# One group's LayerNorm rows transposed by DMA instead of by TensorE, with a new order of work, new PSUM banks and fewer stand-in matmuls

## The edit

The normalised rows of group 2 go another way. ScalarE casts them to float16 in rows (`x1_h`), GpSimd takes the remainder (`x1_l`), and SyncE issues four DMA transposes, one for each of two tiles and two parts, straight into `x1T_h` and `x1T_l` in SBUF. The four TensorE transposes, the cast from PSUM and VectorE's subtraction of this group are gone. The lists of all four compute engines have another order, the banks are given out anew, the bank waits with them, low parts of `h` are divided anew between GpSimd (8, now 4) and VectorE (4, now 8), and `keep_warm` runs 8 matmuls, not 12.

```diff
+DMA_TURNED = (2,)
+X_ORDER = tuple(g for g in range(NG) if g not in DMA_TURNED)
-X1_BANKS = (6, 3, 2, 3)
+X1_BANKS = (1, 3, None, 1)
-H_LO_POOL = [1, 0, 3, 4, 8, 9, 10, 11]
-H_LO_DVE = [2, 5, 7, 6]
+H_LO_POOL = [0, 5, 9, 11]
+H_LO_DVE = [2, 1, 3, 4, 6, 8, 7, 10]
...
+            def turn(g, src, dst, ready, done):
+                i = DMA_TURNED.index(g)
+                sp.wait_ge(ready[i], 1)
+                for t in range(TT):
+                    sp.dma_start_transpose(out=dst[:, g, :, t * P:(t + 1) * P], in_=src[:, i, t, :]).then_inc(done[g], 16)
+            for g in DMA_TURNED:
+                turn(g, x1_h, x1T_h, x1_hi, x1T_hi)
+                turn(g, x1_l, x1T_l, x1_lo, x1T_lo)
...
+            def wait_x1T(part, g):
+                pe.wait_ge(part[g], 16 * TT if g in DMA_TURNED else 1)
...
             keep_warm(7, 5)
             first_xT_part(0)
+            keep_warm(7, 1)
+            first_xT_part(1)
             keep_warm(7, 2)
-            first_xT_part(1)
-            keep_warm(7, 5)
...
             stage_d_gate(3)
             pe.wait_ge(p_ready, 3)
+            stage_c(2)
+            pe.wait_ge(num_ready, 4)
+            stage_d_gate(4)
+            stage_d_gate(5)
+            pe.wait_ge(h_ready, 2)
             stage_d_up(3)
-            pe.wait_ge(num_ready, 4)
-            stage_d_up(4)
-            pe.wait_ge(silgate_ready, 4)
-            stage_d_gate(4)
+            stage_e_high(1)
             pe.wait_ge(h_ready, 3)
-            stage_c(2)
-            pe.wait_ge(h_ready, 4)
-            stage_d_gate(5)
...
-            stage_x(2)
...
             stage_c(3)
+            stage_e_low(3)
+            stage_e_low(5)
+            stage_e_high(5)
             stage_e_high(4)
-            stage_e_high(5)
-            pe.wait_ge(x1T_hi, 3)
-            pe.wait_ge(x1T_lo, 3)
+            pe.wait_ge(s2_ready, 1)
             stage_d_gate(6)
...
+            def x1_hi_part(g):
+                act.wait_ge(x1_ready, g + 1)
+                i = DMA_TURNED.index(g)
+                nc.scalar.copy(x1_h[:, i], x_in[:, g * TT:(g + 1) * TT, :]).then_inc(x1_hi[i], 1)
...
+            layer_norm1(2)
+            x1_hi_part(2)
             silu_g(3)
-            layer_norm1(2)
...
-            x1T_hi_part(2)
...
+            def x1_lo_part(g):
+                i = DMA_TURNED.index(g)
+                pool.wait_ge(x1_hi[i], 1)
+                nc.gpsimd.tensor_sub(x1_l[:, i], x_in[:, g * TT:(g + 1) * TT, :], x1_h[:, i]).then_inc(x1_lo[i], 1)
...
             rstd1_rows(2)
             minus_mean_rstd1(2)
+            x1_lo_part(2)
             p_lo_part(3)
```

More of the change, by code:

```diff
@@ L35 @@
 LAST = NG - 1
[L39 to L47, removed]
-X1_BANKS = (6, 3, 2, 3)
[L49 to L54, removed]
-H_LO_POOL = [1, 0, 3, 4, 8, 9, 10, 11]
-H_LO_DVE = [2, 5, 7, 6]
+XT_BANKS = (3, 0)
+QK_BANKS = (6, 5, 0, 4, 1, 7, 2, 6)
+V_BANKS = (7, 5, 1, 0)
+W_BANKS = (2, 3, 7, 4)
+KV_BANKS = (1, 5, 3, 5)
+TQ_BANKS = (6, 0, 5, 6)
+G_BANKS = (4, 7, 1, 4)
+U_BANKS = (3, 3, 2, 5)
+O_BANKS = (0, 7, 2, 3)
+X1_BANKS = (1, 3, None, 1)
+GATE_BANKS = (2, 3, 7, 1, 6, 3, 7, 2, 3, 4, 3, 2)
+UP_BANKS = (5, 0, 4, 0, 6, 2, 4, 6, 0, 7, 1, 6)
+F_BANKS = (7, 5, 5)
+LAST_F_BANKS = (1, 4)
+F_CLOSED_HIGH, F_CLOSED_LOW = (4,), (1, 7)
+H_LO_POOL = [0, 5, 9, 11]
+H_LO_DVE = [2, 1, 3, 4, 6, 8, 7, 10]
 def post_ln_layer_kernel(nc, x, x_t, w_qkv_t, w_swiglu_t, w_out_t, w_gate_t, w_up_t, w_down_t, out):
@@ L130, in post_ln_layer_kernel @@
         nmr1 = sb("nmr1", [P, NT])
+        x1_h = sb("x1_h", [P, len(DMA_TURNED), TT, D], FP16)
+        x1_l = sb("x1_l", [P, len(DMA_TURNED), TT, D], FP16)
         x1T_h = sb("x1T_h", [P, NG, KC, GT], FP16)
@@ L195, in post_ln_layer_kernel @@
         x1_ready = sem("x1_ready")
-        x1T_filled, x1T_hi, x1T_lo = sem("x1T_filled"), sem("x1T_hi"), sem("x1T_lo")
+        x1T_filled = sem("x1T_filled")
+        x1T_hi = [sem(f"x1T_hi{g}") for g in range(NG)]
+        x1T_lo = [sem(f"x1T_lo{g}") for g in range(NG)]
+        x1_hi = [sem(f"x1_hi{g}") for g in DMA_TURNED]
+        x1_lo = [sem(f"x1_lo{g}") for g in DMA_TURNED]
         gate_filled, up_filled = sem("gate_filled"), sem("up_filled")
@@ L411, in stage_d @@
                 g, jp = k // JP, k % JP
-                pe.wait_ge(x1T_hi, g + 1)
+                wait_x1T(x1T_hi, g)
                 for i in range(2):
@@ L417, in stage_d @@
                         mm(dst, w[:, c, cols], x1T_h[:, g, c, :], start=(c == 0), stop=False)
-                    pe.wait_ge(x1T_lo, g + 1)
+                    wait_x1T(x1T_lo, g)
                     for c in range(KC):
@@ L469, in last_residual2 @@
                 pe.wait_ge(const_step, CONSTS)
-                pe.wait_ge(x1T_hi, NG)
-                pe.wait_ge(x1T_lo, NG)
+                wait_x1T(x1T_hi, LAST)
+                wait_x1T(x1T_lo, LAST)
                 for part in (x1T_h, x1T_l):
@@ L489, in _ @@
             first_xT_part(0)
+            keep_warm(7, 1)
+            first_xT_part(1)
             keep_warm(7, 2)
-            first_xT_part(1)
-            keep_warm(7, 5)
-            pe.wait_ge(first_xT_hi, 1)
-            pe.wait_ge(first_xT_lo, 1)
             first_qk(0, 0)
             first_qk(0, 1)
-            pe.wait_ge(first_xT_hi, 2)
-            pe.wait_ge(first_xT_lo, 2)
             first_qk(1, 0)
@@ L503, in _ @@
             stage_t_w(0)
+            stage_t_kv(0)
             stage_qk(1, 1)
+            pe.wait_ge(ssqk_ready, 1)
+            stage_t_q(0)
+            pe.wait_ge(cumkv_done, 2)
+            stage_qk(2, 0)
             pe.wait_ge(ssqk_ready, 2)
-            pe.wait_ge(tq_ready, 2)
-            stage_t_kv(0)
+            stage_v(1)
+            stage_qk(2, 1)
             pe.wait_ge(cumw_done, 2)
[L509 to L512, removed]
@@ L513, in _ @@
-            stage_v(1)
             stage_qk(3, 0)
-            pe.wait_ge(ssqk_ready, 3)
-            pe.wait_ge(tq_ready, 3)
             stage_t_w(1)
-            pe.wait_ge(ssqk_ready, 4)
-            pe.wait_ge(tq_ready, 4)
+            pe.wait_ge(num_ready, 1)
             stage_qk(3, 1)
             stage_t_kv(1)
-            pe.wait_ge(num_ready, 1)
+            pe.wait_ge(ssqk_ready, 3)
+            stage_t_q(1)
+            pe.wait_ge(ssqk_ready, 4)
+            pe.wait_ge(cumw_done, 4)
@@ L523, in _ @@
             stage_b_first(0)
-            pe.wait_ge(cumw_done, 4)
-            stage_t_q(1)
             stage_b_gate(0)
             stage_b_up(0)
+            pe.wait_ge(ssqk_ready, 5)
+            pe.wait_ge(tq_ready, 5)
+            pe.wait_ge(w_ready, 5)
+            stage_v(2)
             pe.wait_ge(cumkv_done, 4)
-            stage_v(2)
-            pe.wait_ge(p_ready, 1)
-            stage_v(3)
+            stage_t_q(2)
+            pe.wait_ge(ssqk_ready, 6)
+            stage_t_w(2)
@@ L532, in _ @@
             pe.wait_ge(num_ready, 2)
             stage_c(0)
[L534 to L542, removed]
+            pe.wait_ge(silg_ready, 1)
+            stage_t_w(3)
+            pe.wait_ge(cumw_done, 6)
+            pe.wait_ge(p_ready, 1)
@@ L543, in _ @@
             stage_b_first(1)
+            pe.wait_ge(ssqk_ready, 8)
+            stage_t_q(3)
             stage_b_gate(1)
             stage_b_up(1)
-            stage_t_kv(3)
+            pe.wait_ge(s1_ready, 1)
+            stage_v(3)
+            pe.wait_ge(p_ready, 2)
+            stage_t_kv(2)
+            stage_x(0)
             pe.wait_ge(silg_ready, 2)
-            stage_t_w(3)
+            stage_c(1)
+            stage_d_gate(0)
             pe.wait_ge(cumkv_done, 6)
-            stage_t_q(3)
@@ L551, in _ @@
[L551 to L556, removed]
+            stage_d_gate(1)
+            pe.wait_ge(s1_ready, 2)
+            stage_d_gate(2)
             pe.wait_ge(num_ready, 3)
             stage_d_up(0)
-            pe.wait_ge(s1_ready, 2)
-            stage_d_gate(1)
+            pe.wait_ge(kv_ready, 8)
+            stage_d_up(1)
             pe.wait_ge(silgate_ready, 1)
-            stage_d_up(1)
@@ L563, in _ @@
-            stage_d_up(2)
[L564 to L574, removed]
+            stage_b_first(2)
+            pe.wait_ge(h_ready, 1)
+            stage_t_kv(3)
+            stage_b_gate(2)
+            stage_b_up(2)
@@ L575, in _ @@
+            pe.wait_ge(silgate_ready, 2)
+            stage_x(1)
+            pe.wait_ge(silgate_ready, 3)
+            stage_e_high(0)
+            pe.wait_ge(cumw_done, 8)
+            stage_d_up(2)
             stage_e_low(0)
-            stage_e_low(1)
             pe.wait_ge(silg_ready, 3)
@@ L589, in _ @@
             pe.wait_ge(cumkv_done, 8)
             stage_b_first(3)
-            stage_e_high(2)
+            pe.wait_ge(silgate_ready, 5)
+            stage_d_up(4)
             stage_b_gate(3)
             stage_b_up(3)
+            pe.wait_ge(s1_ready, 3)
+            stage_d_up(5)
+            stage_e_high(2)
             stage_e_low(2)
-            pe.wait_ge(silg_ready, 4)
+            pe.wait_ge(p_ready, 4)
```

(227 more changed lines are left out.)

## What the kernel has to compute

```python
def attn(x):                        # x [8, 1024, 256], weights of 256 channels
    q, k, v = split(rms_norm(x) @ w_qkv.T)
    q, k = rms_norm(q), rms_norm(k)
    w = exp(k)
    y = sigmoid(q) * cumsum(w * v, axis=1) / (cumsum(w, axis=1) + 1e-6)
    u, g = split(y @ w_swiglu.T)
    return x + (u * silu(g)) @ w_out.T

def ffn(x):                         # 768 hidden channels, int weights / 127
    return (silu(x @ wg.T) * (x @ wu.T)) @ wd.T

x = layernorm(x + attn(x))
out = layernorm(x + ffn(x))
```

## Where the time went without the edit

| | |
|---|---|
| time, median of 3 runs | 88.31 us (88.07 to 88.35) |
| the profiled execution: its time, its span | 88.97 us, 86.9 us (core 4) |
| busy: PE, DVE, ACT, POOL | 77.2, 64.0, 54.6, 52.1 us |
| TensorE waits the profile names | `wk` L705 1.4, `zeros` L852 1.2, `p_l` L1206 0.9, `qkv_hi` L653 0.7, `y_l` L1202 0.4 us |
| stand-in matmuls L274 | 12, mean 568 ns |
| the chain that ended last | PE 47%, POOL 19%, DMA 11%, ACT 6%, issue 6%, SPq 4%, DVE 3% |
| a 256 KB load or store on the SP queue, issue to landing | `out<-s` 2.6 us, `qkv_st` 5.5 us, `xT_in` 9.2 us |

### Its profile

The page is one execution under the profiler, slowest core; times in us unless marked ns, Lnnn a source line. Parts: engine busy times, 40 slices in busy tenths (PEclk is TensorE's granted clock), DMA queues, the critical chain, the costliest instruction groups (busy, mean ns, idle before and its releaser), DMA issues.

```text
span 86.9 us, 1769 instructions; the slowest of 8 cores (84.7 to 86.9 us)
## 1 busy us (share of the span) xinstructions
PE 77.2 (89%) x612; PEld 60.7 (70%) x612; DVE 64.0 (74%) x118; ACT 54.6 (63%) x130; POOL 52.1 (60%) x87
## 2 busy tenths in 40 slices
PE   4996993999998989997999999999999999999700
PEld 1441462647576969795888988988988988989500
DVE  1016913999999799999999999495984964836850
ACT  5146438999986997882249805817882796852040
POOL 5105185778998896818368907693786140695640
PEclk9999999999999999999999999999999999999995
DMA  1998999880009300000680000000003003000015
GB/s 21 133 270 184 214 248 363 154 154 15 0 8 127 54 0 8 8 0 0 68 113 0 0 8 0 0 0 0 0 8 121 0 0 121 0 8 0 0 57 185
DMA packets 5464, 5.74 MB, mean 66 GB/s; under 512 B 336, under 2 KB 4944, under 8 KB 5456
## 3 DMA queue, kind: packets, MB, share of 16 engines
q1 hardware_dynamic: 3984, 4.33, 18.7%
q0 software_dynamic: 1328, 1.18, 10.3%
q10 hardware_dynamic: 144, 0.13, 0.4%
HBM read 5.77 MB, written 1.05 MB: 78 GB/s over the span
## 4 chain that ended last, share of the span: by engine, by line
PE 47%; POOL 19%; DMA 11%; ACT 6%; issue 6%; SPq 4%; DVE 3%; POOLq 1%; ACTq 0%
PE ps L420 12%; PE ps L417 12%; DMA xT_in<-x_t 11%; PE ps L447 9%; POOL y L1198 4%; PE ps L362 3%; POOL rqk L1191 3%; POOL y_l L1202 3%; POOL p_l L1206 3%; PE ps L356 3%; PE ps L357 3%; PE ps L401 2%; POOL rx L1181 2%; ACT junk_x L678 2%; PE ps L334 2%
## 5 line engine op out<-in xcount | busy, mean ns | idle before, releaser
L928 DVE RECIPROCAL rec<-cum_w 128x256 f32<-128x256 f32 x8 | 13.9, 1736 | 0.0
L1210 POOL TENSOR_TENSOR h_l<-h,h_h 128x512 f16<-128x512 f32 x8 | 9.5, 1199 | 5.4 <-ACT h_h L741 5.4
L979 DVE SCALAR_TENSOR_TENSOR h<-ps,h 128x512 f32<-128x512 f32 x12 | 7.9, 670 | 3.7 <-ACT h L737 1.8
L737 ACT ACTIVATE h<-ps 128x512 f32<-128x512 f32 x12 | 7.0, 592 | 5.1 <-PE ps L420 5.0
L1198 POOL TENSOR_TENSOR y<-y,rec 128x256 f32<-128x256 f32 x8 | 6.7, 839 | 4.8 <-DVE y L934 3.1
L741 ACT CAST h_h<-h 128x512 f16<-128x512 f32 x12 | 7.3, 616 | 3.5 <-DVE h L979 3.5
L417 PE MATMUL ps<-x1T_h,gate_w 128*128 128x256 f16 x48 | 9.2, 273 | 0.0
L420 PE MATMUL ps<-x1T_l,gate_w 128*128 128x256 f16 x48 | 9.2, 273 | 0.0
L417 PE MATMUL ps<-x1T_h,up_w 128*128 128x256 f16 x48 | 9.2, 273 | 0.0
L420 PE MATMUL ps<-x1T_l,up_w 128*128 128x256 f16 x48 | 9.2, 273 | 0.0
L357 PE MATMUL ps<-y_h,swi_lo 128*128 128x256 f16 x32 | 7.6, 272 | 0.0
(11 more groups left out here) (125 smaller groups left out, 222.5 us busy)
## 6 DMA issues: line engine op xcount, KB each, us to landing
qkv_st<-w_qkv_t SPq DMA_DIRECT2D x3, 256.0 KB, 5.5
xT_in<-x_t SPq DMA_DIRECT2D x3, 256.0 KB, 9.2
x_in<-x SPq DMA_DIRECT2D x3, 256.0 KB, 8.9
out<-s SPq DMA_DIRECT2D x3, 256.0 KB, 2.6
swi_st<-w_swiglu_t SPq DMA_DIRECT2D x1, 512.0 KB, 9.0
gate_w<-w_gate_t POOLq DMA_DIRECT2D x1, 384.0 KB, 5.1
up_w<-w_up_t POOLq DMA_DIRECT2D x1, 384.0 KB, 4.7
down_w<-w_down_t POOLq DMA_DIRECT2D x1, 384.0 KB, 5.3
```

Source lines behind the costliest of these rows:

```text
L928: nc.vector.reciprocal(rec[:, g, c, :], cum_w[:, g, c, :]).then_inc(rec_ready, 1)
L979: nc.vector.scalar_tensor_tensor(h[:, k % HB], halves(UP_BANKS[k]), DEQ, h[:, k % HB], ALU.mult, ALU.mult).then_inc(h_ready, 1)
L1210: nc.gpsimd.tensor_sub(h_l[:, k], h[:, k % HB], h_h[:, k]).then_inc(h_lo_pool, 1)
```

## On the chip

About level: a run takes 0.49% more time than it did.

The changed kernel takes 88.56 us (median of 20 runs), the kernel before 88.07 us beside it. The ratio is 1.0049, with a 95% interval of 1.0027 to 1.0071: slower by half a per cent. The ratio leaves out four of the changed kernel's 20 runs, in which one die ran long or the time lay over 1.5% above the quickest.

A forecast was written before the change was run, and what follows sets the result against it. The prediction took TensorE to bound the kernel from 41 to 79 us. It summed 88.3 - 0.44 (transposes) - 0.3 (order) = 87.6 us, range 86.6 to 89.2 us.

The forecast's parts named there:

- the four missing stand-in matmuls: At the start, where TensorE waits for loads and casts: taking out four stand-in matmuls was counted as nothing.
- The four transposes off TensorE: In the stretch from 41 to 79 us that TensorE bounds: four transposes fewer on the chain, 0.44 us saved.
- The DMA transposes land in time: Group 2's low part ready at about 60.5 us; four DMA transposes of about 4 us land without stalling TensorE.
- The new order: Ahead of 41 us: reordered lists take back some of TensorE's 1.26 us of gaps between 26 and 42 us, about 0.3 us.
- The case against the forecast: VectorE and GpSimd late in the first 40 us, or DMA transposes 1.5 us late: 89.1 us; slower overall had 0.30.

## Looking back

### Why the prediction was wrong

The forecast was 87.6 us, faster by about half a per cent; the kernel takes 88.56 us, slower by half a per cent. The time lies in the range of 86.6 to 89.2 us, the direction is wrong.

**Main cause: the four missing stand-in matmuls, which the prediction counted as nothing.** The argument was that these matmuls of zeros at the start stand where TensorE waits for loads and casts. The change took the full clock from TensorE's first real work. With eight stand-ins, six of eight cores ran between three and eight of their first q and k matmuls at half speed, 0.43 us apart and not 0.22 us. That is the lower of the two levels, 1.2 GHz, where before every core ran these matmuls at 2.4 GHz. With twelve put back, everything else as changed, no core had a slow one and the kernel took 87.83 us (0.994 of before); with eight put into the kernel before, everything else untouched, it took 89.50 us (1.0125 of before). So the loss is 0.7 us by the medians and about 1.0 to 1.1 us by the ratios, and it is enough to explain the outcome: without it the changed kernel is the faster one.

The reading that they fill idle time was not quite right either. On the slowest core of before they run up to the first q and k matmul with no wait between. For the quickest core eight stand-ins were the better choice: in the mean over the executions it took 84.1 us in the changed kernel with eight and 84.8 us with twelve, the slowest 86.7 and 86.0 us, the average core 85.4 and 85.5 us. The changed kernel lost by the spread between its cores, not by their mean.

The Trainium skill, "TensorE: Matmul & The Clock Gate", section "What's actually happening", states that the default state is throttled and that activity releases the throttle. By that rule fewer stand-ins can leave TensorE slow, and the traces agree: the slow matmuls came with eight stand-ins in either kernel and never with twelve.

**The slack behind it.** Seven or eight matmuls at 0.21 us more each are 1.5 to 1.7 us. On the slowest core of before, the next stage, the transposes of the exponent of k, waited 1.4 us for it, which would have swallowed most of the loss. On the other cores of before that stage began at 12.7 to 14.3 us and not at 14.75 us, after a wait of 1.0 us or less, so less was swallowed there; with the change it began at up to 15.46 us. What sets the metric is the slowest of eight, and a loss that strikes six of them finds it.

**The four transposes off TensorE, 0.44 us: right.** They hold the chain for 0.44 us where TensorE turns the group, and with them put back in the changed order (twelve stand-ins in both) the kernel was slower by 0.5 us in the medians and 0.6 us in the ratios, 88.31 against 87.83 us.

**The DMA transposes land in time: right, but with a term too small and some luck.** The forecast had the normalised rows ready near 58.5 us (its own 60.64 less 2.6 gives 58.0), the low part ready at 60.5 us, about 4 us for the four transposes, and the end just in time for a first gate matmul at 64.71 us. The rows were ready at 58.54 us and the low part at 60.4 us. But the four took 6.2 us, from 59.2 to 65.4 us, since each held the queue for 1.2 us and the low part had to stand behind 2.5 us of issuing the high part. For the need at 64.71 us that the forecast went by, this is 0.7 us late. It was in time because in the new order, on this core, the first gate matmul came at 66.04 us and the first that reads the low part at 66.26 us, which leaves 0.9 us to spare.

**The new order gives 0.3 us: not shown.** With twelve stand-ins and TensorE's transposes, so with nothing but order, banks and division new, the ratio was 1.0011 (0.9977 to 1.0045), which leaves room for a gain of 0.2 us at most. The forecast hoped to close some of TensorE's gaps of 1.26 us in three windows between 26 and 42 us. From 22 to 42 us the slowest cores had 1.37 us of gaps before and 1.33 us with the change: the gaps moved and stayed.

**The case against the forecast** that it named itself was late vector engines or late DMA transposes. Neither cost it: the order alone is neutral and TensorE did not wait for the transposes.

The sum, as ratios to before: order 1.001, DMA transposes 0.993, stand-ins 1.011, in all 1.005, which is what was measured. The last factor is the quotient of the changed kernel and the one with twelve stand-ins, so the product closes by construction; the independent check is the kernel before with eight stand-ins, 1.0125 (1.0066 to 1.0183), an interval that holds 1.011.

### What to carry to other kernels

Work that fills a wait is free only as work: ask what state it keeps up, and after a stand-in is taken out, look at the spacing of the first real matmuls on every core, not only on the slowest one. Which of the four missing stand-ins counts, and whether nine or ten would do, no run here tells. When several things change at once, price the small ones too; here the smallest edit outweighed the one in the title. Moving four transposes from a full TensorE to a DMA queue paid what the chain showed, as the rows were ready 7.5 us before they were needed.

### What the hardware showed

- The granted clock of a window can read 1.00 while matmuls of 512 columns start 0.43 us apart: core 4 of the changed kernel had eight such ones between 6.5 and 10.5 us at a clock of 1.00. The timeline of that core:

```profile
4.89 1.06 PE L293 MATMUL ps<-zeros 128*128 128x512 f16 x2
6.55 0.59 PE L308 MATMUL ps<-qkv_hi,xT_h 128*128 128x512 f16 x1 [0.60 <-ACT qkv_hi L664]
...
10.25 0.57 PE L312 MATMUL ps<-qkv_lo,xT_h 128*128 128x512 f16 x1
10.66 0.38 PE L308 MATMUL ps<-qkv_hi,xT_h 128*128 128x512 f16 x1
```

```profile
6.00:10.00 4.00, 3.28 (x8) 0.92 (x9) 2.61 (x5) 1.39 (x4) 0.59 (x1) 1.00 1.02 303
```

  This core had not come up to the full clock before 10.25 us, while core 3 had come up (three at 0.38 us from 7.28 us) and fell back from 9.2 us, behind a wait of 0.89 us. What decides between the two, these runs do not show. The Trainium skill, "TensorE: Matmul & The Clock Gate", section "Seeing it yourself", warns that the trace's clock events on trn2 have been observed to be unreliable. The trace agrees: 1.00 is shown in 6 to 10 us, where this core's matmuls run at half speed.
- A DMA transpose of 128 x 256 float16 from SBUF to SBUF held the issuing queue for 1.21 to 1.24 us, where the plain store of 256 KB took 0.39 us to issue; it landed 2.3 to 2.4 us after its issue started. With the four in the kernel the packets of the slowest core went from 5464 to 6616.
